# Expert down weights of a mixture-of-experts kernel: from one resident tile indexed by TensorE registers to a ring fetched per tile

## The chip, the cores and the metric

The kernel runs on one core of a Trainium2 chip. The metric is the device time of one execution in microseconds (us). The core has five engines with a queue of instructions each: TensorE (PE in the rows, its weight loads PEld), VectorE (DVE), ScalarE (ACT), GpSimd (POOL) and SyncE (SP), which only waits and issues DMAs. The engines signal to each other by semaphores. Sixteen DMA engines, shared by all queues, move data between DRAM (HBM) and the on-chip memory.

## The reference

4096 tokens of width 128 go through two macaron layers. The part that the change touches is the mixture of experts of layer 1, which is used twice; the rest is shortened to its names.

```python
def _expert(x, Wg, Wu, Wd):                      # Wg, Wu: (256, 128); Wd: (128, 256)
    return silu(x @ Wg.T) * (x @ Wu.T) @ Wd.T

def _L1_ffn_ref(x, Wg_s, Wu_s, Wd_s, Wg, Wu, Wd, Wr, rb):
    shared = _expert(x, Wg_s, Wu_s, Wd_s)
    probs = sigmoid(einsum('bsh,eh->bse', x, Wr) + rb)
    scores, idx = top_k(probs, 2)                # 2 of 8 experts per token
    cw = (one_hot(idx, 8) * scores[..., None]).sum(-2)
    out = shared
    for e in range(8):
        out = out + cw[..., e:e + 1] * _expert(x, Wg[e], Wu[e], Wd[e])
    return out

x = x + 0.5 * _L0_ffn_ref(layernorm(x), ...)     # quantized matmul
x = x + _L0_attn_ref(layernorm(x), ...)          # recurrent block and its own FFN
x = x + 0.5 * _L0_ffn_ref(layernorm(x), ...)
x = x + 0.5 * _L1_ffn_ref(layernorm(x), ...)     # pass 0
x = x + _L1_attn_ref(layernorm(x), ...)          # gated linear attention
x = x + 0.5 * _L1_ffn_ref(layernorm(x), ...)     # pass 1
```

All of it is in float32.

## The kernel before

The tokens are split into 8 units of 512. Each engine has one queue, written out by hand: a long list of calls such as `x_tensor(pe, p, s)`, in which the stages of different units alternate. The names' first letters are the stages: q is the quantized matmul, f and m the recurrent block with its FFN, r the router, e the shared expert, x the routed experts, c the adding of their results, g the linear attention, o the output.

**Routing.** For each unit GpSimd scatters its rows (token, score, destination), two per token, into regions of `rows_by_expert` in DRAM, one region per expert: 8 indirect DMAs per unit and pass (L795, 128 in all). VectorE works out, in five waves of units, two tables: `etab`, the expert of each tile, and `rtab`, the row at which the tile starts.

**Expert tiles.** A tile is 128 rows of one expert; a pass has 71 tiles (`NT`), two passes 142. Tile `j` of pass `p` has the number `g = 71 p + j`. Its way:

- SyncE loads its rows: `t_load_sync`, `tin` <- `rows_by_expert`, 65 KB, into a ring of 12 (`RING`); a slot is free when the result of the tile 12 before has been stored.
- SyncE loads the expert's gate and up weights: `t_weights_sync`, `twt` <- `moe_gu`, 256 KB, into a ring of 4 (`WRING`). It waits until the up matmuls of tile g-4 are done (`s_tgu`). For each chunk of up to 4 tiles (`CHUNK`) the row starts and the experts are read from the tables into SyncE's registers first, a TENSOR_LOAD each (`values_of`, L954).
- TensorE's step `s` (`x_tensor`) does, in this order: the down matmuls of tile s-5 (L1012), the transpose of tile s (L1018), the gate and up matmuls of tile s-2 (L1033). In float32 each matmul shows as two in the profile, so a tile has 4, 1 and 8 of them.
- ScalarE copies the transpose (`tint`, L1044), applies silu (`tsil`, L1051) and scales the result (`tout`, L1056); VectorE multiplies (`thidt`, L1072); GpSimd scatters the result into `rows_done` (L1083). Later SyncE fetches `rows_done` by units (`c_fetch_sync`, L1107).

**The down weights.** All nine experts' down weights (eight routed, one shared) lie in `e_dn` on chip, loaded by one DMA of 1152 KB at the start (L1388), ahead of 25 DMAs that fill `rows_by_expert` with zeros. For the down matmuls TensorE must know the tile's expert: once per chunk it waits for the table and reads up to four experts into its own registers (`values_of`, a TENSOR_LOAD), and each of a tile's two matmul calls has the address worked out from a register by a FUSED_REGOPS of TensorE's sequencer (the order prints it as ISA). The semaphores named below are `s_table` (tables ready), `s_thid` (thidt written), `s_ttc` and `s_tyc` (transpose and result copied out), `s_tdn` (down matmuls done), `s_tgu` (up matmuls done), `s_wt0` to `s_wt3` (weights landed, 16 per DMA), `s_in0` to `s_in11` (rows landed) and `s_st0` to `s_st11` (result of a slot stored).

Of the kernel before, what the change touches and what calls it, by code (L numbers as in the profile page):

```python
# [34 lines left out]
RING, TURNS, WRING = 12, 4, 4  # L35
# [45 lines left out]
def macaron_kernel(nc, x_in, wq64, cols_in, rows_in, l0_sq, l0_gu, l0_dn, l1_sq, moe_gu, moe_dn, moe_r,  # L81
                   consts_in, masks_in, rows_by_expert, rows_done, out):
    with ExitStack() as ctx:
        def sb(name, shape, dt=F32):
            return ctx.enter_context(nc.sbuf_tensor(name, shape, dt))
# [21 lines left out]
        e_dn = sb("e_dn", [P, E_ALL, IJ, P])  # L107
# [98 lines left out]
        twt = [sb(f"twt{k}", [P, 2, INNER]) for k in range(WRING)]  # L206
        tint = [sb(f"tint{k}", [P, P]) for k in range(TURNS)]
# [710 lines left out]
        def e_down_tensor(pe, u, p):  # L918
            pe.wait_ge(s_sh, IJ * n(u, p))
            for t in range(TILES):  # L920
                for j in range(IJ):
                    m = pe.matmul(bank[E_BANK][:, t * P:(t + 1) * P], ehid[u % 2][:, j, t * P:(t + 1) * P],  # L922
                                  e_dn[:, SHARED, j, :], start=(j == 0), stop=(j == IJ - 1))
            m.then_inc(s_sd, 1)
# [16 lines left out]
        row_at, expert_sp, expert_pe = {}, {}, {}  # L941
# [33 lines left out]
        def t_weights_sync(sp_, p, j):  # L975
            g = p * NT + j
            if chunk_at(j):
                sp_.wait_ge(s_table, WAVES * p + wave_of(j) + 1)
                expert_sp.update(values_of(ENG.SP, etab[p], chunk_at(j), E_ROUTED))
            if g >= WRING:  # L980
                sp_.wait_ge(s_tgu, g - WRING + 1)
            sp_.dma_start(twt[g % WRING][:, :, :], moe_gu[:, bass.ds(expert_sp[j], 1), :, :].rearrange("p e a n -> p (e a) n")
                          ).then_inc(s_wt[g % WRING], 16)

        def x_tensor(pe, p, s):
# [18 lines left out]
            if s >= LAG_DOWN and s - LAG_DOWN < NT:  # L1004
                j = s - LAG_DOWN
                g = p * NT + j
                if chunk_at(j):
                    pe.wait_ge(s_table, WAVES * p + wave_of(j) + 1)
                    expert_pe.update(values_of(ENG.PE, etab[p], chunk_at(j), E_ROUTED))
                pe.wait_ge(s_thid, g + 1)  # L1010
                for c in range(IJ):
                    m = pe.matmul(bank[b][:, P:2 * P], thidt[g % TURNS][:, c, :], e_dn[:, expert_pe[j], c, :],  # L1012
                                  start=(c == 0), stop=(c == IJ - 1))
# [5 lines left out]
            if s >= LAG_UP and s - LAG_UP < NT:  # L1019
# [9 lines left out]
                pe.wait_ge(s_wt[g % WRING], 16 * (g // WRING + 1))  # L1029
# [348 lines left out]
        def k_loads_sync(sp_):  # L1378
# [9 lines left out]
            sp_.dma_start(e_dn[:, :, :, :], moe_dn).then_inc(s_load2, 16)  # L1388
# [2040 lines left out]
```

## Time and profile before

| | |
|---|---|
| three runs | 826.81, 844.0, 845.75 us; median 844.0 |
| profiled execution | 829.95 us |
| its span, first to last instruction | 827.9 us |
| mean granted clock of TensorE | 0.921 of full speed |
| TensorE busy | 668.8 us, 81% |
| VectorE, ScalarE, GpSimd busy | 61%, 47%, 47% |
| moved by DMA | 100.96 MB, 122 GB/s in the mean |

The spans of pass 0's tiles and pass 1's tiles are about 195 to 489 us and 524 to 813 us. In a row of the grouped view stand the line, engine, operation and names (out<-in), the count, then busy time and the mean of one in ns, then the engine's idle time just ahead of such instructions and what ended it. "issue" means that nothing the profile shows ended the wait, or that it was over more than 1 us before. Durations of a TensorE matmul overlap with the next one's, so the distance of starts tells the rate.

### The profile page before, as it was taken

To read this page: it belongs to the slowest core of one execution; us is meant where nothing else is said; L and a number is where in the kernel's file an instruction comes from. 1 tells how busy PE (TensorE), PEld (TensorE's weight loads), DVE (VectorE), ACT (ScalarE), POOL (GpSimd) and SP (SyncE) were. 2 spreads that over 40 slices of the span, in tenths; PEclk is the share of its full clock that TensorE was granted. 3 is DMA by queue.
4 is the path that set the end of the run, shared out by engine and by line. 5 is a ranking of instruction groups with operands and counts; after the bars stand their busy time and mean duration, and the time that the engine had idled before them with its cause. 6 is when DMAs were issued, how large, how long until landed. Compare 5 with 4: busy or idle time off the path is not lost.

```text
span 827.9 us, 14395 instructions
## 1 busy us (share of the span) xinstructions
PE 668.8 (81%) x4168; PEld 526.5 (64%) x4168; DVE 504.8 (61%) x1724; ACT 391.2 (47%) x984; POOL 386.0 (47%) x411
## 2 busy tenths in 40 slices
PE   0679999988989888686958997787997798567885
PEld 0335556555666777575956876566976797446774
DVE  5956877899764653362348878667554655352245
ACT  2479878885656325232426362541563135222441
POOL 3425424386465565554434073535445432544453
PEclk9789999999999889897989999998997799778997
DMA  9991000013123346463672011322422343234687
GB/s 348 410 410 43 1 2 0 1 37 91 43 82 101 106 108 182 120 173 108 190 245 76 29 61 55 93 72 73 127 81 81 83 123 90 80 96 126 188 264 277
DMA packets 60124, 100.96 MB, mean 122 GB/s; under 512 B 10288, under 2 KB 28592, under 8 KB 59792
## 3 DMA queue, kind: packets, MB, share of 16 engines
q1 hardware_dynamic: 50832, 81.52, 32.3%
q0 software_dynamic: 8640, 17.84, 6.2%
q8 instruction: 35, 0.57, 0.3%
q10 hardware_dynamic: 576, 0.69, 0.2%
q14 instruction: 41, 0.34, 0.1%
HBM read 61.79 MB, written 38.23 MB: 121 GB/s over the span
## 4 chain that ended last, share of the span: by engine, by line
PE 55%; DVE 13%; issue 12%; ACT 8%; another core or an unknown queue 7%; DMA 2%; POOL 2%; SPq 1%; ACTq 0%; DVEq 0%; POOLq 0%
PE bank L1033 14%; PE bank L1012 7%; PE bank L1240 5%; PE bank L483 3%; PE bank L307 3%; PE bank L897 3%; PE bank L908 2%; PE bank L636 2%; PE bank L922 2%; PE bank L650 2%; PE bank L1018 2%; PE bank L312 1%; PE bank L665 1%; ACT xx L352 1%
## 5 line engine op out<-in xcount | busy, mean ns | idle before, releaser
L1033 PE MATMUL bank<-tint,twt 128*128 128x128 f32 x1136 | 166.4, 293 | 15.7 <-issue 8.5
L795 POOL DMA_INDIRECT rows_by_expert<-xx,sidx x128 | 125.4, 980 | 101.0 <-DVE xx L776 65.6
L1033 PEld LDWEIGHTS bank<-tint,twt 128*128 128x128 f32 x1136 | 152.3, 208 | 18.3 <-issue 9.4
L1083 POOL DMA_INDIRECT rows_done<-tout,tin x98 | 95.8, 978 | 122.8 <-ACT tout L1056 105.0
L1012 PE MATMUL bank<-e_dn,thidt 128*128 x568 | 99.1, 299 | 49.7 <-issue 36.5
L1012 PEld LDWEIGHTS bank<-e_dn,thidt 128*128 128x128 f32 x568 | 82.8, 205 | 76.4 <-issue 76.3
L1072 DVE TENSOR_TENSOR thidt<-tsil,bank 128x256 f32<-128x256 f32 x142 | 58.9, 419 | 113.6 <-ACT tsil L1051 85.3
L1051 ACT ACTIVATE tsil<-bank 128x256 f32<-128x256 f32 x142 | 54.7, 385 | 106.5 <-PE bank L1033 70.1
L1044 ACT ACTIVATE tint<-bank 128x128 f32<-128x128 f32 x142 | 39.2, 277 | 137.9 <-PE bank L1018 77.4
L1240 PE MATMUL bank<-bufA,bufB 128*128 128x128 f32 x448 | 64.0, 291 | 7.7 <-issue 3.4
L1083 POOL DMA_INDIRECT rows_done<-tout,tdst x44 | 43.6, 991 | 56.8 <-ACT tout L1056 37.9
L1240 PEld LDWEIGHTS bank<-bufA,bufB 128*128 128x128 f32 x448 | 58.5, 203 | 14.4 <-issue 9.7
L1056 ACT ACTIVATE tout<-bank,tin 128x128 f32<-128x128 f32 x142 | 51.9, 366 | 3.8 <-PE bank L1012 3.8
L1018 PE MATMUL bank<-consts,tin 128*128 128x128 f32 x142 | 41.0, 290 | 4.0 <-DMA tin<-rows_by_expert 3.4
L922 PE MATMUL bank<-e_dn,ehid 128*128 128x128 f32 x256 | 35.4, 293 | 10.3 <-issue 9.7
L908 PE MATMUL bank<-xtr,s_gu 128*128 128x512 f32 x64 | 35.3, 634 | 9.5 <-issue 5.4
L922 PEld LDWEIGHTS bank<-e_dn,ehid 128*128 128x128 f32 x256 | 33.2, 208 | 12.0 <-issue 11.0
L897 PE MATMUL bank<-xtr,s_gu 128*128 128x512 f32 x64 | 34.5, 622 | 5.2 <-DVE x L928 2.6
L916 DVE TENSOR_TENSOR ehid<-egate,bank 128x512 f32<-128x512 f32 x32 | 21.9, 683 | 22.9 <-remote 17.1
L636 PE MATMUL bank<-ut,w_gu 128*128 128x512 f32 x64 | 33.8, 609 | 2.3 <-ACT gate L643 1.4
L650 PE MATMUL bank<-ut,w_gu 128*128 128x512 f32 x64 | 33.3, 601 | 2.0 <-DVE hid L659 2.0
L1257 DVE TENSOR_TENSOR bufA<-bufA,tseg 128x256 f32<-128x256 f32 x56 | 23.8, 424 | 17.4 <-PE bank L1240 8.2
(269 smaller groups left out, 1374.9 us busy)
## 6 DMA issues: line engine op xcount, KB each, us to landing
twt<-moe_gu SPq DMA_DIRECT2D x142, 256.0 KB
rows_by_expert<-tout SPq DMA_DIRECT2D x25, 715.0 KB, 20.3
tin<-rows_by_expert SPq DMA_DIRECT2D x142, 65.0 KB
hid<-rows_done SPq DMA_DIRECT2D x12, 512.0 KB, 3.6
x<-x_in SPq DMA_DIRECT2D x8, 256.0 KB, 6.2
rows_by_expert<-xx,sidx POOLq DMA_INDIRECT x128
out<-x SPq DMA_DIRECT2D x8, 256.0 KB
rows_done<-tout,tin POOLq DMA_INDIRECT x98
```

What stands on the lines that cost most here:

```text
L795: pool.indirect_dma_start(out=rows_by_expert, out_offset=bass.IndirectOffsetOnAxis(ap=sidx[h][:, k:k + 1], axis=0), in_=xx[h][:, r, t, :], ...
L897: pe.matmul(bank[E_BANK][:, :], s_gu[:, 0, j * P:(j + 1) * P], xtr[u % 2][:, :], start=True, stop=True).then_inc(s_sg, 1)
L908: pe.matmul(bank[E_BANK][:, :], s_gu[:, 1, j * P:(j + 1) * P], xtr[u % 2][:, :], start=True, stop=True).then_inc(s_su, 1)
L922: m = pe.matmul(bank[E_BANK][:, t * P:(t + 1) * P], ehid[u % 2][:, j, t * P:(t + 1) * P], e_dn[:, SHARED, j, :], start=(j == 0), stop=(j = ...
L1012: m = pe.matmul(bank[b][:, P:2 * P], thidt[g % TURNS][:, c, :], e_dn[:, expert_pe[j], c, :], start=(c == 0), stop=(c == IJ - 1))
L1018: pe.transpose(bank[b][:, 0:P], tin[g % RING][:, 0:D], ident).then_inc(s_tt, 1)
L1033: m = pe.matmul(bank[UP_BANKS[p][j]][:, c * P:(c + 1) * P], weights[:, c * P:(c + 1) * P], tint[g % TURNS][:, :], start=True, stop=True)
L1051: act.activation(tsil[g % TURNS][:, :], bank[UP_BANKS[p][j]][:, 0:INNER], ACT.Silu).then_inc(s_tsil, 1)
L1056: act.activation(tout[:, g % RING, :], bank[IO_BANKS[p][j + LAG_DOWN]][:, P:2 * P], ACT.Copy, scale=tin[g % RING][:, ROW_SCORE:ROW_SCORE + ...
L1072: dve.tensor_tensor(thidt[g % TURNS][:, :, :].rearrange("p j c -> p (j c)"), tsil[g % TURNS][:, :], bank[UP_BANKS[p][j]][:, INNER:2 * INNE ...
L1083: pool.indirect_dma_start(out=rows_done, out_offset=bass.IndirectOffsetOnAxis(ap=dst, axis=0), in_=tout[:, g % RING, :], in_offset=None).t ...
L1240: m = pe.matmul(gb(u, lv % 2)[:, c * P:(c + 1) * P], bufB[h][:, c * P:(c + 1) * P], bufA[h][:, c * P:(c + 1) * P], start=True, stop=True)
```

## The change

`e_dn` goes. The shared expert's down weights stay resident in a tile of their own (`s_dn`). A routed tile's down weights are fetched by SyncE right behind its up weights, 128 KB, into a ring of eight (`twd`, `DRING`), with one more wait ahead of the pair (the down matmuls of tile g-8 done). Both transfers count on the same semaphore, so the up matmuls wait for 32 in place of 16 per turn. TensorE's down matmuls read `twd` at a fixed address; its table loads and registers go.

```diff
@@ -32,7 +32,7 @@
 REGION = TOKENS + P
 ROW = D + 2
 ROW_DST, ROW_SCORE = D, D + 1
-RING, TURNS, WRING = 12, 4, 4
+RING, TURNS, WRING, DRING = 12, 4, 4, 8
 CHUNK = 4
 LEVELS = 7
 LN_EPS, RMS_EPS, Q_EPS = 1e-5, 1e-6, 1e-6
@@ -104,7 +104,7 @@
         w_dn = sb("w_dn", [P, HJ, P])
         a_sq = sb("a_sq", [P, 5, P])
         s_gu = sb("s_gu", [P, 2, INNER])
-        e_dn = sb("e_dn", [P, E_ALL, IJ, P])
+        s_dn = sb("s_dn", [P, IJ, P])
         w_r = sb("w_r", [P, E_ROUTED])
         wq = sb("wq", [P, P])
         masks = sb("masks", [P, (LEVELS - 1) * 256 + GROUP], U8)
@@ -204,6 +204,7 @@
         tdst = sb("tdst", [P, RING], I32)
         tout = sb("tout", [P, RING, P])
         twt = [sb(f"twt{k}", [P, 2, INNER]) for k in range(WRING)]
+        twd = [sb(f"twd{k}", [P, IJ, P]) for k in range(DRING)]
         tint = [sb(f"tint{k}", [P, P]) for k in range(TURNS)]
         tsil = [sb(f"tsil{k}", [P, INNER]) for k in range(TURNS)]
         thidt = [sb(f"thidt{k}", [P, IJ, P]) for k in range(TURNS)]
@@ -920,7 +921,7 @@
             for t in range(TILES):
                 for j in range(IJ):
                     m = pe.matmul(bank[E_BANK][:, t * P:(t + 1) * P], ehid[u % 2][:, j, t * P:(t + 1) * P],
-                                  e_dn[:, SHARED, j, :], start=(j == 0), stop=(j == IJ - 1))
+                                  s_dn[:, j, :], start=(j == 0), stop=(j == IJ - 1))
             m.then_inc(s_sd, 1)
 
         def e_add_vector(dve, u, p):
@@ -938,7 +939,7 @@
         IO_BANKS = [[(1, 2)[s % 2] if s < SWITCH else (6, 7)[s % 2] for s in range(STEPS)],
                     [5 if s < TAIL else (5, 0)[s % 2] for s in range(STEPS)]]
         TOP_ROW = E_ROUTED * REGION + (E_ROUTED - 1) * P
-        row_at, expert_sp, expert_pe = {}, {}, {}
+        row_at, expert_sp = {}, {}
 
         def wave_of(j):
             return max(w for w in range(WAVES) if WAVE_START[w] <= j)
@@ -979,7 +980,11 @@
                 expert_sp.update(values_of(ENG.SP, etab[p], chunk_at(j), E_ROUTED))
             if g >= WRING:
                 sp_.wait_ge(s_tgu, g - WRING + 1)
+            if g >= DRING:
+                sp_.wait_ge(s_tdn, g - DRING + 1)
             sp_.dma_start(twt[g % WRING][:, :, :], moe_gu[:, bass.ds(expert_sp[j], 1), :, :].rearrange("p e a n -> p (e a) n")
+                          ).then_inc(s_wt[g % WRING], 16)
+            sp_.dma_start(twd[g % DRING][:, :, :], moe_dn[:, bass.ds(expert_sp[j], 1), :, :].rearrange("p e c n -> p (e c) n")
                           ).then_inc(s_wt[g % WRING], 16)
 
         def x_tensor(pe, p, s):
@@ -1004,12 +1009,9 @@
             if s >= LAG_DOWN and s - LAG_DOWN < NT:
                 j = s - LAG_DOWN
                 g = p * NT + j
-                if chunk_at(j):
-                    pe.wait_ge(s_table, WAVES * p + wave_of(j) + 1)
-                    expert_pe.update(values_of(ENG.PE, etab[p], chunk_at(j), E_ROUTED))
                 pe.wait_ge(s_thid, g + 1)
                 for c in range(IJ):
-                    m = pe.matmul(bank[b][:, P:2 * P], thidt[g % TURNS][:, c, :], e_dn[:, expert_pe[j], c, :],
+                    m = pe.matmul(bank[b][:, P:2 * P], thidt[g % TURNS][:, c, :], twd[g % DRING][:, c, :],
                                   start=(c == 0), stop=(c == IJ - 1))
                 m.then_inc(s_tdn, 1)
             if s < NT:
@@ -1026,7 +1028,7 @@
                     pe.wait_ge(s_xq, 2 * UNITS)
                 elif p == 0 and j:
                     pe.wait_ge(s_xl, UNITS)
-                pe.wait_ge(s_wt[g % WRING], 16 * (g // WRING + 1))
+                pe.wait_ge(s_wt[g % WRING], 32 * (g // WRING + 1))
                 pe.wait_ge(s_ttc, g + 1)
                 weights = twt[g % WRING][:, :, :].rearrange("p a n -> p (a n)")
                 for c in range(2 * IJ):
@@ -1385,7 +1387,7 @@
             sp_.dma_start(w_r[:, :], moe_r).then_inc(s_load, 16)
             sp_.dma_start(a_sq[:, :, :], l1_sq).then_inc(s_load2, 16)
             sp_.dma_start(s_gu[:, :, :], moe_gu[:, SHARED, :, :]).then_inc(s_load2, 16)
-            sp_.dma_start(e_dn[:, :, :, :], moe_dn).then_inc(s_load2, 16)
+            sp_.dma_start(s_dn[:, :, :], moe_dn[:, SHARED, :, :]).then_inc(s_load2, 16)
             sp_.wait_ge(s_pool_const, 1)
             for e in range(E_ALL):
                 rows_e = P * ZERO_ROWS * (ZERO_PARTS if e < E_ROUTED else 1)
```

Two places in the order of instructions show it. The first is TensorE's queue at the end of step 5 of pass 0, with the down matmuls of tile 0, the transpose of tile 5 and the up matmuls of tile 3. Before:

```order
L307 MATMUL bank<-wq,qit 128x128 x3
L954 TENSOR_LOAD etab [waits s_table,s_ttc]
L1012 ISA [waits s_thid]
L1012 MATMUL bank<-e_dn,thidt 128x128
L1012 ISA
L1012 MATMUL bank<-e_dn,thidt 128x128
L1018 MATMUL bank<-consts,tin 128x128 [waits s_in5]
L1033 MATMUL bank<-tint,twt 128x128 [waits s_ttc,s_wt3,s_thid]
```

After the change the same stretch of TensorE's queue (lines have moved by one or two):

```order
L308 MATMUL bank<-wq,qit 128x128 x3
L1014 MATMUL bank<-twd,thidt 128x128 [waits s_thid,s_ttc]
L1014 MATMUL bank<-twd,thidt 128x128
L1020 MATMUL bank<-consts,tin 128x128 [waits s_in5]
L1035 MATMUL bank<-tint,twt 128x128 [waits s_ttc,s_wt3,s_thid]
```

The table load and both ISA rows are gone, and the wait for `s_thid` stands on the matmul itself; no matmul has changed its place. Over the whole queue 38 loads and 284 ISA rows go.

The second place is SyncE's queue at tile 61 of pass 1 (its up weights, and the rows of tile 62), with buffer numbers. Before:

```order
L954 TENSOR_LOAD etab1 [waits s_table]
L982 ISA [waits s_tgu]
L982 DMA twt0<-moe_gu 128x512
L973 ISA [waits s_st1]
L973 DMA tin1<-rows_by_expert 128x130
```

After the change, at the same tile:

```order
L955 TENSOR_LOAD etab1 [waits s_table]
L985 ISA [waits s_tdn,s_tgu]
L985 DMA twt0<-moe_gu 128x512
L987 ISA
L987 DMA twd4<-moe_dn 128x256
L974 ISA [waits s_st1]
L974 DMA tin1<-rows_by_expert 128x130
```

A DMA and its ISA now stand between the up weights and the next tile's rows, and the wait names `s_tdn` too. This comes 142 times; otherwise SyncE's queue is as it was.

## Rows read from the trace of the kernel before

**Rows 1.** The page, busy time, share of span and instructions by engine.

```profile
PE 668.8 (81%) x4168; PEld 526.5 (64%) x4168; DVE 504.8 (61%) x1724; ACT 391.2 (47%) x984; POOL 386.0 (47%) x411
```

**Rows 2.** The page, chain of work that ended last, by engine.

```profile
PE 55%; DVE 13%; issue 12%; ACT 8%; another core or an unknown queue 7%; DMA 2%; POOL 2%; SPq 1%; ACTq 0%; DVEq 0%; POOLq 0%
```

**Rows 3.** Groups by line, TensorE; columns: count | busy, mean ns | idle before.

```profile
L1033 PE MATMUL bank<-tint,twt 128*128 128x128 f32 x1136 | 166.4, 293 | 15.7 <-issue 8.5 <-DVE thidt L1072 6.9 <-DVE x L672 0.3
...
L1012 PE MATMUL bank<-e_dn,thidt 128*128 x568 | 99.1, 299 | 49.7 <-issue 36.5 <-ACT tint L1044 6.9 <-DVE thidt L1072 5.4
```

**Rows 4.** Line L954; ns min/median/max, first and last start in us.

```profile
L954 SPq TENSOR_LOAD <-etab x38: 13/866/1044, 195.4 to 802.7; - x38
L954 PEldq TENSOR_LOAD <-etab x38: 310/1000/1609, 226.1 to 812.1; - x38
```

**Rows 5.** Line L1012, TensorE's sequencer.

```profile
L1012 PEldq FUSED_REGOPS  x284: 46/46/46, 226.7 to 813.5; - x142
```

**Rows 6.** A load, and first and last idle behind loads; start, us, what, [idle].

```profile
L954 PEldq TENSOR_LOAD <-etab x1: 1000/1000/1000, 341.7 to 341.7; - x1
...
345.12 0.27 PE L1012 MATMUL bank<-e_dn,thidt 128*128 x1 [1.24 <-issue]
...
812.83 0.71 PE L1012 MATMUL bank<-e_dn,thidt 128*128 x4 [0.96 <-DVE thidt L1072]
```

**Rows 7.** Timeline of SyncE, 402 to 410 us.

```profile
402.16 0.33 SPq L982 DMA_DIRECT2D twt<-moe_gu  x1
402.68 0.33 SPq L973 DMA_DIRECT2D tin<-rows_by_expert  x1
```

**Rows 8.** Timeline of TensorE, 402 to 410 us, transposes of two tiles.

```profile
404.90 0.27 PE L1018 MATMUL bank<-consts,tin 128*128 128x128 f32 x1
...
406.35 0.27 PE L1018 MATMUL bank<-consts,tin 128*128 128x128 f32 x1
```

**Rows 9.** Line L982 in 307:326, 394:414, 764:784, 784:806 (columns as rows 4).

```profile
L982 SPq DMA_DIRECT2D twt<-moe_gu x10: 184/333/467, 306.7 to 325.0; - x10
...
L982 SPq DMA_DIRECT2D twt<-moe_gu x10: 332/333/681, 394.0 to 410.9; - x10
...
L982 SPq DMA_DIRECT2D twt<-moe_gu x10: 18/333/491, 763.7 to 782.0; - x10
...
L982 SPq DMA_DIRECT2D twt<-moe_gu x12: 17/333/333, 784.5 to 804.3; - x12
```

**Rows 10.** SyncE's waits in the same stretches: us in total, times, longest.

```profile
SPq L982 <- PE bank L1033: 2.6, 3, 1.2
...
SPq L982 <- PE bank L1033: 2.5, 2, 1.8
...
SPq L982 <- PE bank L1033: 4.9, 4, 1.6
...
SPq L982 <- PE bank L1033: 2.3, 3, 1.4
```

**Rows 11.** A stretch: length, busy (count) of PE, PEld, DVE, ACT, POOL, clock, DMA share, GB/s.

```profile
784.00:806.00 22.00, 19.25 (x158) 17.70 (x157) 8.94 (x28) 9.84 (x34) 11.49 (x13) 1.00 0.84 249
```

**Rows 12.** Timeline of TensorE, 427 to 431 us.

```profile
429.84 1.41 PE L1033 MATMUL bank<-tint,twt 128*128 128x128 f32 x5 [5.59 <-issue]
```

**Rows 13.** DMA issues (KB, us to landing), and GpSimd's scatters (columns as rows 4).

```profile
e_dn<-moe_dn SPq DMA_DIRECT2D x1, 1152.0 KB, 12.0
...
L795 POOL DMA_INDIRECT rows_by_expert<-xx,sidx x128: 952/958/1410, 164.8 to 750.5; - x128
```

**Rows 14.** Timeline of all engines, 626 to 634 us.

```profile
626.06 1.06 PE L1033 MATMUL bank<-tint,twt 128*128 128x128 f32 x8
...
627.60 0.96 POOL L795 DMA_INDIRECT rows_by_expert<-xx,sidx  x1 [0.30 <-issue]
...
632.87 0.38 ACT L1051 ACTIVATE tsil<-bank 128x256 f32<-128x256 f32 x1 [2.56 <-remote]
...
633.72 0.58 PE L1012 MATMUL bank<-e_dn,thidt 128*128 x1 [5.81 <-issue]
```

## Prediction

> **What bounds the kernel now.** I read the busy shares first. TensorE is busy for 668.8 of 827.9 us, 81%, and nothing else passes 64% [rows 1]. The chain of work that ended last comes second: TensorE 55%, and 12% "issue", time in which an engine waited for nothing that the profile shows [rows 2]. So TensorE sets the time, and 159 us (827.9 - 668.8) lie idle on it. The third view, grouped by line, shows where the change touches that idle time: the down matmuls of the expert tiles (L1012) have 49.7 us of idle time just ahead of them, 36.5 of it "issue"; the up matmuls (L1033), twice as many, have 15.7 [rows 3]. The last views are the instructions of TensorE's sequencer, and SyncE's queue in the dense stretches of tiles.
>
> **What it removes on TensorE.** Each chunk of up to four tiles has one TENSOR_LOAD that fetches the tiles' experts into registers: 38 in two passes, 1.00 us in the median [rows 4]. Each tile has two FUSED_REGOPS (the address, "ISA" in the order), 284 of 46 ns [rows 5]. All go. What did they cost? The sequencer runs ahead of the array, and a load costs only what is left when the queue runs dry. I followed all 38 on the timeline. Behind 23 the next down matmul starts with at most 0.1 us of idle time; behind 15 TensorE idles, 14.9 us in all, the first at 345.12 (1.24 us; its load stands at 341.7), the last at 812.83 (0.96) [rows 6]. A load can explain no more than its own length and the regop behind it, some 1.1 us; with each idle capped there 10.0 us are left. Bounds: nothing, if another wait ends at the same moment (four of the 15 are ended by VectorE's thidt, as the last one is), and 14.9. I take 7, nearer to the cap, since the other eleven end with no other wait named.
>
> The Trainium skill, "DMA: Bandwidth & Descriptors", section "Latency and other measured facts", puts the floor of a `tensor_load` at about 600 ns. The row says 1000 here, so the trace disagrees upward; by the page's figure the cap would be 0.7 us, the 10.0 would become 7.5 (an estimate), and the sum below would end 1.8 us later.
>
> The 284 FUSED_REGOPS are 284 x 0.046 = 13.1 us if all were open. They are sequencer work under a queue that still holds matmuls, and only show after a dry queue; between nothing and 13.1 I take 2, near the lower bound, because the matmul's mean is 299 ns at L1012 and 293 at L1033, which has no regops [rows 3].
>
> **What it adds on SyncE.** Each tile gets a second fetch. In SyncE's queue a fetch of weights and the next of rows start 0.52 us apart [rows 7]: regop, move, issue. So 142 x 0.52 = 74 us go into SyncE's queue, and that is hidden where SyncE waits for TensorE to free the ring of up weights. Where tiles stand thick it does not wait much. TensorE does a tile in 1.45 us there (406.35 - 404.90) [rows 8]. SyncE needs two fetches and a half of a table load (0.87 us each [rows 4]), 2 x 0.52 + 0.44 = 1.48 us: level with TensorE. Afterwards it needs 2.00. The thick stretches that I found, their tiles (fetches of up weights [rows 9]) and SyncE's waits for the ring there [rows 10]:
> - 307 to 326: 10 x 0.52 = 5.2, against 2.6 of waits: 2.6 over
> - 394 to 414: 5.2 against 2.5: 2.7 over
> - 764 to 784: 5.2 against 4.9: 0.3 over
> - 784 to 806: 12 x 0.52 = 6.2 against 2.3: 3.9 over
>
> That is 9.5 us by which SyncE would fall behind. Bounds: 9.5, if every bit of it reaches TensorE, and nothing, if the rows already fetched into the ring of twelve and the weights in the ring of four outlast each stretch. I take 6, nearer to the upper end, because these loads are placed close to their use.
>
> **What it adds on the DMA engines.** 142 x 128 KB, 18.6 MB more on 101. In the thickest stretch the engines move 249 GB/s at a share of 0.84 [rows 11], so about 296 at a full share; 131 KB at 296 GB/s are 0.44 us per tile. The matmul at L1033 now waits for both transfers (32 in place of 16). That delay counts only where weights are last already. I see one such place: the idle of 5.59 us ahead of L1033 at 429.84 [rows 12], just after SyncE had fetches of finished rows to issue ahead of the weights. There I add a slot and a transfer, 0.52 + 0.44, 1 us. Elsewhere the lower bound is nothing, the upper one 42 tiles x 0.44 = 18.5 us in the four stretches; I take nothing there, since TensorE's idle time at L1033 is 15.7 us in all and 6.9 of that waits for VectorE [rows 3].
>
> **What costs nothing.** The new wait of SyncE on s_tdn is for the down matmuls of tile g-8; in TensorE's order these stand ahead of the up matmuls of tile g-4, for which the same instruction waits already (s_tgu). Behind it in SyncE's queue stand the rows of later tiles, but they would wait no longer than now. The 1152 KB load at the start becomes 128 KB; it is covered by the time until the first scatter into the zeroed rows, at 164.8 us, long after that load and the fills behind it [rows 13]. If this cover were gone, the start would gain the transfer time of 1 MB, 3.5 us at 296 GB/s. The shared expert reads the same numbers from a smaller tile; its matmuls don't change.
>
> **The sum.** The profiled execution took 829.95 us, its span 827.9 and 2.05 around it. 829.95 - 7 - 2 + 6 + 1 = 828. The three runs shown are 826.81, 844.0 and 845.75; their median, 844.0, stands 14 us above the profiled execution. My sum is for an execution like the profiled one, and the range takes in that spread.
>
> **Rivals.**
>
 Against it speaks the largest kind of case: ahead of 633.72 TensorE idles for 5.81 us, but ScalarE's silu, which needs the up matmuls that ended by 627.12, starts only at 632.87. TensorE's signal arrived 5.7 us late, while GpSimd's scatters ran back to back (one of them at 627.60) [rows 14]. No register is at work there. It needs 17 us of net gain to count as faster, 24 with the 7 of losses: most of the 36.5.
>
> *Slower: the second fetch makes weights the last wait in all thick stretches.* Then each of the 42 tiles there costs a slot and a transfer, 42 x (0.52 + 0.44) = 40 us, less the 12.3 us of waits that SyncE has there [rows 9, 10], 28 in all: 829.95 + 28 - 9 = 849. For it: SyncE's 2.00 us per tile against TensorE's 1.45, and a share of 0.84 before anything is added. Against it: 12 rows and 4 weights are fetched ahead, and the thick stretches hold 42 of 142 tiles. It decides when the second fetch lands later than the ring's reserve, a share of the engines near 1 throughout a stretch. The Trainium skill, on the same page, section "Rules for kernel authors", speaks for this side: at least 1 MiB per DMA, and many small transfers should be made one large one. The change does the reverse, one load of 1152 KB for 142 of 128 KB. No row here shows what that costs once the transfers are hidden.
>
> *No change at all:* the idle behind the loads is filled by the next wait, and SyncE's slots fit into its waits: 829.95, 830.
>
> **How the numbers follow.** Chances: the sum with its own range of 818 to 838, 0.45; no change at all, 0.17; faster by the register path, wholly or for the most part, 0.20; slower by the second fetch, 0.18. About 2% is what a measurement of this kernel can tell from no change; so faster 0.20, same 0.62, slower 0.18. With all gains at their bounds and no loss the time would be 829.95 - 28 = 802; with no gain and all losses at their bounds, 829.95 + 9.5 + 18.5 + 1 = 859. Eight times in ten: 812 to 849, which leaves out the far part of the faster rival and the last 10 us of the slower end, and holds the runs' own spread.
>
> **What would show it.** No TENSOR_LOAD and no FUSED_REGOPS on TensorE; the "issue" idle at the down matmuls lower by 7 to 10 us and not by 36 (if by 36, the faster rival holds); late signals during GpSimd's scatters as before. 142 fetches of twd by SyncE, each 0.52 us behind that of twt; SyncE's waits for the ring in the four stretches near zero. New or longer idle time ahead of the transposes (L1018 now) or the up matmuls between 394 and 414 and between 784 and 806, 6 or 7 us in all; if it is over 20 us, the slower rival holds. The prediction is wrong if TensorE's idle time ends more than 17 us from 159 at the same busy time.

## The result and the profile after

The changed kernel took 844.46 us in the median of ten runs, the kernel before 832.62 us in the median of ten on the same chip: a ratio of 1.013, 95% interval 1.0076 to 1.0184. The ratio counts only executions within 1.5% of the fastest of their kernel; the slower ones, which both kernels have, are left out. The kernel is slower by 1.3%, some 11 us. 828 was predicted, no change or slightly faster.

The profiled execution of the changed kernel took 840.03 us, 10.1 more than the one of before. Its page, with busy time by engine and the chain that ended last:

```profile
PE 670.0 (80%) x4168; PEld 528.6 (63%) x4168; DVE 505.0 (60%) x1724; ACT 390.7 (47%) x984; POOL 386.3 (46%) x411
...
PE 41%; DVE 13%; issue 13%; another core or an unknown queue 10%; SPq 9%; ACT 7%; DMA 4%; POOL 2%; POOLq 0%; ACTq 0%; DVEq 0%
```

TensorE's busy time is what it was (670.0 against 668.8 in [rows 1]); its idle time went from 159.1 to 837.9 - 670.0 = 167.9 us. In the chain SyncE (SPq) went from 1% [rows 2] to 9%: a queue that only issues DMAs now sets the time in places. The three groups of the expert tiles (columns as [rows 3]):

```profile
L1035 PE MATMUL bank<-tint,twt 128*128 128x128 f32 x1136 | 167.8, 293 | 26.6 <-issue 18.1 <-DVE thidt L1074 8.2
L1014 PE MATMUL bank<-twd,thidt 128*128 128x128 f32 x568 | 96.2, 295 | 28.6 <-issue 16.6 <-DVE thidt L1074 8.3 <-ACT tint L1046 2.8
L1020 PE MATMUL bank<-consts,tin 128*128 128x128 f32 x142 | 42.1, 297 | 18.5 <-DMA tin<-rows_by_expert 16.5 <-issue 2.0
```

The idle time ahead of the down matmuls fell by 21.1 us (49.7 in [rows 3]), that ahead of the up matmuls rose by 10.9 (15.7 there). The new wait is at the transposes, 18.5 us where 4.0 stood before, 16.5 of it for a tile's rows to land. One such place on TensorE's timeline:

```profile
795.07 0.61 PE L1014 MATMUL bank<-twd,thidt 128*128 128x128 f32 x4
798.73 0.48 PE L1020 MATMUL bank<-consts,tin 128*128 128x128 f32 x1 [3.04 <-DMA tin<-rows_by_expert]
799.00 1.92 PE L1035 MATMUL bank<-tint,twt 128*128 128x128 f32 x8
```

SyncE's timeline says why these rows came so late (the row loads at 788.47 are two, the second at 790.03):

```profile
788.47 1.89 SPq L974 DMA_DIRECT2D tin<-rows_by_expert  x2
790.87 0.06 SPq L985 DMA_DIRECT2D twt<-moe_gu  x1
791.12 0.33 SPq L987 DMA_DIRECT2D twd<-moe_dn  x1
791.68 0.33 SPq L985 DMA_DIRECT2D twt<-moe_gu  x1
792.20 0.33 SPq L987 DMA_DIRECT2D twd<-moe_dn  x1
793.74 0.33 SPq L985 DMA_DIRECT2D twt<-moe_gu  x1
794.26 0.33 SPq L987 DMA_DIRECT2D twd<-moe_dn  x1
794.78 0.33 SPq L974 DMA_DIRECT2D tin<-rows_by_expert  x1
```

Between the rows of one tile and of the next stand six fetches of weights, three of them new; two of these are 0.52 us behind their partner. The rows go out at 794.78, 0.9 us before TensorE runs out of work at 795.7, and its transpose starts 3.95 us after they went out, with the DMA engines at a share of 0.87 (the first row below). This stall costs more than its length: the eight up matmuls behind it take 1.92 us in place of 1.06 [rows 14]. The rows of two stretches (columns as [rows 11]) show the granted clock at half, 0.50, right behind 3 us in which TensorE did almost nothing:

```profile
796.00:799.00 3.00, 0.27 (x2) 0.28 (x2) 0.11 (x1) 0.00 (x0) 0.96 (x1) 0.96 0.87 266
799.00:801.00 2.00, 2.00 (x11) 2.00 (x11) 0.16 (x1) 0.33 (x2) 0.00 (x0) 0.50 0.86 252
```

### The profile page after: what moved, and what is told of

It is laid out like the page before. It is cut to its first block, busy times and chain, and to the rows that moved or that the text cites. A ratio compares the mean times of both kernels' runs of the same rounds, so it can differ in the third digit from the quotient of the medians.

```text
span 837.9 us, 14633 instructions
## 1 busy us (share of the span) xinstructions
PE 670.0 (80%) x4168; PEld 528.6 (63%) x4168; DVE 505.0 (60%) x1724; ACT 390.7 (47%) x984; POOL 386.3 (46%) x411
## 4 chain that ended last, share of the span: by engine, by line
PE 41%; DVE 13%; issue 13%; another core or an unknown queue 10%; SPq 9%; ACT 7%; DMA 4%; POOL 2%; POOLq 0%; ACTq 0%; DVEq 0%
PE bank L1035 8%; PE bank L1242 4%; PE bank L1014 4%; PE bank L484 3%; PE bank L308 3%; DMA tin<-rows_by_expert 2%; PE bank L637 2%; SPq L955 2%; SPq L985 2%; SPq L974 2%; SPq L987 2%; PE bank L923 2%; PE bank L909 2%; PE bank L651 2%
## 5 line engine op out<-in xcount | busy, mean ns | idle before, releaser
L1035 PE MATMUL bank<-tint,twt 128*128 128x128 f32 x1136 | 167.8, 293 | 26.6 <-issue 18.1
L1014 PE MATMUL bank<-twd,thidt 128*128 128x128 f32 x568 | 96.2, 295 | 28.6 <-issue 16.6
L1014 PEld LDWEIGHTS bank<-twd,thidt 128*128 128x128 f32 x568 | 83.7, 206 | 49.8 <-issue 39.6
L1242 PEld LDWEIGHTS bank<-bufA,bufB 128*128 128x128 f32 x448 | 60.3, 209 | 12.9 <-issue 10.0
L1020 PE MATMUL bank<-consts,tin 128*128 128x128 f32 x142 | 42.1, 297 | 18.5 <-DMA tin<-rows_by_expert 16.5
L923 PE MATMUL bank<-s_dn,ehid 128*128 128x128 f32 x256 | 37.4, 303 | 10.6 <-issue 7.5
L923 PEld LDWEIGHTS bank<-s_dn,ehid 128*128 128x128 f32 x256 | 35.3, 217 | 11.7 <-issue 8.2
L1020 PEld LDWEIGHTS bank<-consts,tin 128*128 128x128 f32 x142 | 21.7, 153 | 23.2 <-DMA tin<-rows_by_expert 19.2
L1259 DVE TENSOR_TENSOR bufA<-bufA,tseg 128x256 f32<-128x256 f32 x56 | 23.8, 426 | 19.7 <-remote 10.8
L637 PE MATMUL bank<-ut,w_gu 128*128 128x512 f32 x64 | 33.8, 609 | 2.3 <-ACT gate L644 1.3
## 6 DMA issues: line engine op xcount, KB each, us to landing
rows_by_expert<-tout SPq DMA_DIRECT2D x25, 715.0 KB, 20.1
```

The lines of the kernel that those rows point to most:

```text
L637: pe.matmul(bank[M_BANK][:, :], w_gu[:, 0, j * P:(j + 1) * P], ut[u % 2][:, :], start=True, stop=True).then_inc(s_fg, 1)
L1020: pe.transpose(bank[b][:, 0:P], tin[g % RING][:, 0:D], ident).then_inc(s_tt, 1)
L1035: m = pe.matmul(bank[UP_BANKS[p][j]][:, c * P:(c + 1) * P], weights[:, c * P:(c + 1) * P], tint[g % TURNS][:, :], start=True, stop=True)
L1242: m = pe.matmul(gb(u, lv % 2)[:, c * P:(c + 1) * P], bufB[h][:, c * P:(c + 1) * P], bufA[h][:, c * P:(c + 1) * P], start=True, stop=True)
```

## The experiments

Each set of runs stood on one chip together with the kernel before. Its median was 846.49 us beside the first set, 835.91 beside the second, 835.76 beside the third and 846.92 beside the last run, so ratios are compared, not times; the interval of a difference of two (+-) is the root of the sum of their squares. Two theories stand against each other throughout: the loss is SyncE's time per tile, or it is the second transfer itself (bytes, or a later landing). Beside them: how large the gain on TensorE is. Several kernels leave something out of the computation, as said with each, and serve for timing alone.

**Half of the change: no registers, no fetch.** In the kernel before:

```diff
-                if chunk_at(j):
-                    pe.wait_ge(s_table, WAVES * p + wave_of(j) + 1)
-                    expert_pe.update(values_of(ENG.PE, etab[p], chunk_at(j), E_ROUTED))
...
-                    m = pe.matmul(bank[b][:, P:2 * P], thidt[g % TURNS][:, c, :], e_dn[:, expert_pe[j], c, :],
+                    m = pe.matmul(bank[b][:, P:2 * P], thidt[g % TURNS][:, c, :], e_dn[:, j % E_ROUTED, c, :],
```

> The kernel before with its resident down weights, but TensorE takes expert j mod 8 for tile j at a fixed address: no table loads and no registers on TensorE, and no fetch of down weights either. The choice of the expert is left out, so the numbers are those of other experts. It is the gain half of the change alone. Theory A (the registers cost what the change's trace shows: idle time at the down matmuls 49.7 to 28.6 us, 21 us less): about 812 against 833 for the kernel before, a ratio of 0.975, and idle time at the down matmuls of 25 to 32 us. Theory B (the prediction's sum, 9 us): about 824, ratio 0.99, and the rest of the 21 us turns up as longer idle time at the up matmuls.

Measured: 0.9867 [0.9802, 0.9932], a gain of 11 us (+-5), nearer to B. Its profile has neither theory's idle times:

```profile
L1030 PE MATMUL bank<-tint,twt 128*128 128x128 f32 x1136 | 164.0, 290 | 20.5 <-issue 11.5 <-DVE thidt L1069 8.6 <-DVE x L672 0.3
L1009 PE MATMUL bank<-e_dn,thidt 128*128 128x128 f32 x568 | 96.2, 293 | 41.2 <-issue 41.2
L1015 PE MATMUL bank<-consts,tin 128*128 128x128 f32 x142 | 40.8, 289 | 5.0 <-issue 2.4 <-DMA tin<-rows_by_expert 2.1 <-DMA twt<-moe_gu 0.5
```

Without any register TensorE still has 41.2 us of "issue" idle time ahead of the down matmuls. So most of the 36.5 us of [rows 3] is not the registers', and most of the 21.1 us that vanished there after the change did not come from them. The likely reading is that a tile that is late at its transpose has nothing left to wait for at its down matmuls; no run tests it.

**One DMA in place of two.** Gate, up and down weights lie side by side in DRAM, and the rings in one tile, so that 384 KB go in one DMA:

```diff
-            sp_.dma_start(twt[g % WRING][:, :, :], moe_gu[:, bass.ds(expert_sp[j], 1), :, :].rearrange("p e a n -> p (e a) n")
-                          ).then_inc(s_wt[g % WRING], 16)
-            sp_.dma_start(twd[g % DRING][:, :, :], moe_dn[:, bass.ds(expert_sp[j], 1), :, :].rearrange("p e c n -> p (e c) n")
+            a = 1 if down_at(g) else 0
+            sp_.dma_start(twa[:, a:a + 3, g % WRING, :], moe_w[:, bass.ds(expert_sp[j], 1), a:a + 3, :].rearrange("p e a n -> p (e a) n")
                           ).then_inc(s_wt[g % WRING], 16)
```

> The changed kernel with gate, up and down weights of an expert side by side in DRAM, and one DMA of 384 KB per tile in place of 256 and 128 KB. The bytes, the rings, the waits and the place in SyncE's queue are the same; one slot of SyncE per tile is gone. Theory A (SyncE's slots are the loss): the idle time at the transposes that rows end falls from 16.5 us to under 6, and the time is 820 or less, 20 to 25 us under the changed kernel (844), ratio to the kernel before 0.985 or less. Theory B (the bytes, or the up matmuls' wait for 384 KB, are the loss): it stays within 5 us of 844, ratio 1.01.

Measured: 0.9919 [0.9877, 0.9961], nearer to A (0.985) than to B (1.01), with an interval that holds neither. The wait for rows fell to 9.0 us, not under 6:

```profile
L1021 PE MATMUL bank<-consts,tin 128*128 128x128 f32 x142 | 41.2, 291 | 12.8 <-DMA tin<-rows_by_expert 9.0 <-issue 3.8
```

All bytes are still moved; 1.013 - 0.992 = 2.1%, 18 us (+-6), came back with one slot of SyncE per tile. What is left over the fixed address, 0.5% (4 us, +-7), is what the bytes can claim here. This version is faster than the changed kernel and than the one before.

**The slot without the bytes.** The second fetch takes one partition, and TensorE reads resident weights:

```diff
-            sp_.dma_start(twd[g % DRING][:, :, :], moe_dn[:, bass.ds(expert_sp[j], 1), :, :].rearrange("p e c n -> p (e c) n")
+            sp_.dma_start(twd[g % DRING][0:1, :, :], moe_dn[0:1, bass.ds(expert_sp[j], 1), :, :].rearrange("p e c n -> p (e c) n")
...
-                    m = pe.matmul(bank[b][:, P:2 * P], thidt[g % TURNS][:, c, :], twd[g % DRING][:, c, :],
+                    m = pe.matmul(bank[b][:, P:2 * P], thidt[g % TURNS][:, c, :], s_dn[:, c, :],
```

> The changed kernel with the second fetch cut to one partition, 1 KB in place of 128 KB; TensorE reads the shared expert's resident down weights for every tile, so the routed experts' down weights are left out of the result. All 142 slots in SyncE's queue and all waits stay, the 18.6 MB go. Theory A (slots): as slow as the changed kernel, 840 to 844, ratio 1.01, idle time at the transposes ended by rows above 12 us. Theory B (bytes): back to the time of the fixed address without fetches, about 815, ratio 0.98, and that idle time near the 3.4 us of before.

Measured: 1.0051 [1.0009, 1.0093], and 12.2 us of waiting for rows:

```profile
L1020 PE MATMUL bank<-consts,tin 128*128 128x128 f32 x142 | 41.8, 296 | 15.6 <-DMA tin<-rows_by_expert 12.2 <-DMA twd<-moe_dn 2.4 <-issue 0.8
```

Against the fixed address that is 1.8%, 15 us (+-7), with 142 slots and hardly a byte, nearer to A. The slots are most of the loss. The other 0.8% (+-0.7) up to the changed kernel is just clear of nothing, so the bytes may have a share; the next kernel, with all the bytes and on the same chip, stands only 0.35% (+-0.6) above this one.

**Fewer table loads on SyncE.** `CHUNK` 8 in place of 4 in the changed kernel.

> The changed kernel with chunks of up to 8 tiles in place of 4, so SyncE reads its two tables about half as often: some 36 of its 76 loads of 0.87 us go, 0.2 us per tile in thick stretches. TensorE has no loads any more. Theory A (SyncE's queue is the bound in thick stretches): 5 to 9 us faster than the changed kernel, 836 to 839, ratio 1.004. Theory B (bytes or waits for landing): no change, 844, ratio 1.013.

Measured: 1.0086 [1.0038, 1.0135], not to be told from the changed kernel. The run settles nothing, since its premise was wrong. A load's duration, changed kernel (38 per table) and this one (20), columns as [rows 4]:

```profile
L955 SPq TENSOR_LOAD <-etab x38: 10/866/1038, 194.5 to 811.8; - x38
```

```profile
L955 SPq TENSOR_LOAD <-etab x20: 283/1667/1905, 196.8 to 820.5; - x20
```

38 x 0.87 and 20 x 1.67 are both 33 us: in the median a load costs some 0.2 us per value that it reads, and half as many loads of twice the size free nothing. The Trainium skill, "Runtime: NRT & Kernel Launch", section "Instruction fetch mechanics", gives about 200 ns per register; these rows agree.

**The changed kernel once more.**

> The changed kernel once more, so that the kernels of this set stand against it on one chip. Every theory expects the ratio to the kernel before that it had, 1.013, between 1.008 and 1.018.

Measured: 1.0142 [1.0028, 1.0256].

**Meant to keep the loads without the registers, and the registers without the loads.** Both in the kernel before: the first has only the last pair of lines of the first diff above; the second loads four experts once per pass and uses them in turn.

```diff
-                if chunk_at(j):
+                if j == 0:
...
-                    m = pe.matmul(bank[b][:, P:2 * P], thidt[g % TURNS][:, c, :], e_dn[:, expert_pe[j], c, :],
+                    m = pe.matmul(bank[b][:, P:2 * P], thidt[g % TURNS][:, c, :], e_dn[:, expert_pe[j % len(chunk_at(0))], c, :],
```

> The kernel before with TensorE's 38 table loads kept, but fixed addresses for the down matmuls (expert j mod 8 for tile j, so the choice of the expert is left out): the 284 FUSED_REGOPS go, the loads stay. The fixed address without loads had a ratio of 0.987 to the kernel before, a gain of 11 us. Theory A (the prediction's split, loads 7 of 9): most of the gain is not there, ratio 0.995 to 1.000. Theory B (the registers in the address, and the waits that stand on the FUSED_REGOPS in place of the matmul, carry the gain): ratio 0.985 to 0.990.

> The kernel before with TensorE's registers kept and its table loads taken away but for one per pass: the four registers of the first chunk serve all tiles in turn (expert of tile j mod 4 for tile j, so the choice of the expert is left out), and all 284 FUSED_REGOPS stay. The counterpart of the run that kept the loads and had fixed addresses (ratio 0.990; without either 0.987). Theory A (the prediction's split: loads 7 of 9 us): most of the gain is here, ratio 0.988 to 0.992. Theory B (registers and the waits that stand on the FUSED_REGOPS carry it, loads 3 us of 11): ratio 0.993 to 1.000.

Measured: 0.9903 [0.9842, 0.9964] for the first, 0.9932 [0.9883, 0.9980] for the second. Neither kernel is what its expectation calls it, so they do not split the gain. The trace of the first has no TENSOR_LOAD and no FUSED_REGOPS on TensorE: as no address uses the values, the loads are gone too, and 34 semaphore instructions of 51 ns stand in their place. The trace of the second has 2 loads and 16 FUSED_REGOPS, not 284: the addresses of four registers that serve a whole pass are worked out once. The rows of TensorE's sequencer (columns as [rows 4]), first kernel, then second:

```profile
L954 PEldq EVENT_SEMAPHORE  x34: 51/51/51, 252.4 to 798.8; - x34
```

```profile
L954 PEldq TENSOR_LOAD <-etab x2: 343/432/522, 225.7 to 552.5; - x2
...
L1012 PEldq FUSED_REGOPS  x16: 46/46/46, 226.3 to 577.7; - x16
```

So both are, but for these few instructions, the half change once more. Three kernels without loads and registers stand at 0.987, 0.990 and 0.993; together, each weighted by its interval, that is 0.991 (+-0.003), a gain of 8 us (+-3). How it divides between loads and registers no run shows. Counted from 0.991 in place of 0.987, the costs above get some 3 us smaller: 12 us (+-5) for the slots without the bytes, 1 us (+-5) for one DMA with all of them. What follows is counted from 0.991.

**Where the slots cost.** The second fetch everywhere but at the 42 tiles of the four thick stretches, and (without the "not" in the first line) there alone; the other tiles read the shared expert's resident weights.

```diff
+        def fetched(g):
+            return not (21 <= g <= 30 or 50 <= g <= 59 or g >= 120)
...
+            if fetched(g):
+                sp_.dma_start(twd[g % DRING][:, :, :], moe_dn[:, bass.ds(expert_sp[j], 1), :, :].rearrange("p e c n -> p (e c) n")
```

> The changed kernel without the second fetch at the 42 tiles of the prediction's four thick stretches (tiles 21 to 30, 50 to 59 and 120 to 141 of 142); these take the shared expert's resident down weights, so their own are left out of the result. 100 fetches are left. Theory A (the prediction's place: the loss lies in the four stretches alone): as the fixed address without fetches, ratio 0.985 to 0.990. Theory B (SyncE's slots cost wherever tiles follow each other, above all between 350 and 375 and at the start of pass 1, which the prediction left out): ratio 0.997 to 1.005, with idle time at the transposes of tiles 36 to 46 as in the changed kernel (5 us) and none after tile 120.

> The complement: the second fetch only at the 42 tiles of the four thick stretches, the other 100 take the shared expert's resident down weights (their own are left out of the result). Theory A (loss in the four stretches alone): ratio 1.008 to 1.015, as the changed kernel. Theory B (loss elsewhere too): ratio 0.993 to 1.003, with idle time at the transposes after tile 126 as in the changed kernel (6 us) and none at tiles 36 to 46.

Measured: 0.9945 [0.9894, 0.9997] with the 100 fetches outside, 1.0040 [0.9977, 1.0102] with the 42 inside. Against 0.991 that is 0.4% (3 us, +-5) and 1.3% (11 us, +-6), together 14 of the 19 us that the whole fetch costs (1.013 - 0.991 = 2.2%, +-5). Neither theory's bounds hold fully: the 42 fetches inside, 30% of all, cost more than half, and whether the others cost anything is not certain from these intervals.

**SyncE's time freed, with both fetches and all bytes kept.** The fetches of the changed kernel read from fixed addresses, without SyncE's table of experts and the wait for it; `twd` is fetched in the same way as `twt`:

```diff
-            if chunk_at(j):
-                sp_.wait_ge(s_table, WAVES * p + wave_of(j) + 1)
-                expert_sp.update(values_of(ENG.SP, etab[p], chunk_at(j), E_ROUTED))
...
-            sp_.dma_start(twt[g % WRING][:, :, :], moe_gu[:, bass.ds(expert_sp[j], 1), :, :].rearrange("p e a n -> p (e a) n")
+            sp_.dma_start(twt[g % WRING][:, :, :], moe_gu[:, j % E_ROUTED, :, :]
```

> The changed kernel with SyncE's fetches of up and down weights from fixed addresses (expert j mod 8 for tile j, so the choice of the expert is left out): both fetches of every tile, all bytes, rings and waits stay, but SyncE's 38 loads of the table of experts (0.87 us each, 33 us in all, 0.22 us per tile) and the register instruction ahead of each fetch go. The run with chunks of 8 was meant to do this and did not: a load took 1.67 us for twice the values. Theory A (what costs is SyncE's time per tile, 2.0 us against TensorE's 1.45 in the thick stretches): 1.7 us or less per tile, so a good half of the loss goes, ratio 0.995 to 1.004. Theory B (the second DMA itself costs, in the DMA engines or by landing later, whatever SyncE's time): ratio 1.010 to 1.016, as the changed kernel.

Measured: 0.9919 [0.9884, 0.9954]: more came back than A expected. 284 DMAs, 37 MB of up and 19 MB of down weights, and the up matmuls' wait for both are all still there. SyncE's time per tile is less, by 38 loads, 284 FUSED_REGOPS and as many MOVEs in all, and 2.1% of the time (18 us, +-5) is gone. The wait for the table that goes with them stands ahead of the first row load of each wave all the same; beyond that only the order differs in which the experts' weights are read. That tells the two theories apart. The wait for rows is down from 16.5 to 5.2 us:

```profile
L1017 PE MATMUL bank<-consts,tin 128*128 128x128 f32 x142 | 41.1, 291 | 11.6 <-DMA tin<-rows_by_expert 5.2 <-issue 4.9 <-DMA twd<-moe_dn 1.5
```

Not every stall goes. The tile shown above at 798.73 (tile 133) waits 2.8 us at its transpose here too, and 2.7 with one DMA, so that stall is not one that SyncE's time alone makes.

How fast SyncE gets through the last tiles shows in the fetches of up weights from 784 to 819 us (columns as [rows 4]); of the changed kernel, of that with the small second fetch, of that with fixed addresses for SyncE, and of that without fetches:

```profile
L985 SPq DMA_DIRECT2D twt<-moe_gu x15: 3/332/333, 784.4 to 814.2; - x15
```

```profile
L985 SPq DMA_DIRECT2D twt<-moe_gu x15: 3/332/338, 785.9 to 817.5; - x15
```

```profile
L982 SPq DMA_DIRECT2D twt<-moe_gu x12: 328/374/1407, 785.6 to 807.0; - x12
```

```profile
L982 SPq DMA_DIRECT2D twt<-moe_gu x12: 6/332/642, 785.6 to 805.3; - x12
```

From first to last that is 29.8 / 14 = 2.13 us per tile in the changed kernel, 21.4 / 11 = 1.95 with fixed addresses, 19.7 / 11 = 1.79 without fetches, and 1.80 in the kernel before [rows 9]. With the small fetch the window ends before the last tiles; from its fetch of tile 130 (800.2 us) to that of tile 141, the last (824.1 us), it is 2.17, where the changed kernel has 2.12.

**Two versions with one DMA.** Both drop the wait for `s_tdn`, which TensorE's order implies; the first also issues 24 row loads one fetch earlier (tiles 38 to 46 and 127 to 141):

```diff
-            if g >= DRING:
-                sp_.wait_ge(s_tdn, g - DRING + 1)
...
-            t_weights_sync(sp_, 1, j)
-            t_load_sync(sp_, 1, k)
+            t_load_sync(sp_, 1, k)
+            t_weights_sync(sp_, 1, j)
```

> A version from the runs so far: one DMA of 384 KB per tile, without SyncE's wait for the down matmuls of tile g-8 (TensorE works in order, so the wait for the up matmuls of tile g-4 holds it already; one semaphore instruction of 0.06 us less per tile), and the row loads of tiles 38 to 46 and 127 to 141 one fetch of weights earlier in SyncE's queue, 24 loads. One DMA alone had 0.992, no fetch at all 0.987. Theory A (rows issued too late are what is left of the cost): idle time at the transposes under 6 us in place of 12.8, ratio 0.985 to 0.990. Theory B (the rows' own wait for their slot of the ring then holds up the weights behind it): idle time turns up at the up matmuls, ratio 0.992 or more.

> The version with one DMA of 384 KB per tile and without the second wait, with the row loads in their old places. Both theories on the slots: SyncE's queue is 142 x 0.06 = 9 us shorter in all, 0.06 of some 1.5 us per tile, so within 3 us of the version with one DMA: ratio 0.988 to 0.993. If the wait itself had held up the fetches, 0.985 or less.

Measured: 1.0005 [0.9969, 1.0042] with the rows first, 0.9950 [0.9903, 0.9996] without that. The first did what was asked of it and lost: the wait for rows is gone (1.2 us), and the idle time stands at the up matmuls, as B has it.

```profile
L1033 PE MATMUL bank<-tint,twa 128*128 128x128 f32 x1136 | 166.6, 293 | 32.6 <-issue 16.9 <-DVE thidt L1072 14.5 <-DVE x L672 1.2
...
L1019 PE MATMUL bank<-consts,tin 128*128 128x128 f32 x142 | 41.3, 292 | 5.9 <-issue 4.7 <-DMA tin<-rows_by_expert 1.2
```

Here another order of the full queue only moved the wait. The wait for `s_tdn` was worth nothing that can be measured. Of all kernels that compute the reference, the one with one DMA per tile is the fastest by its ratio (0.992), with the one of 0.995 beside it; their intervals overlap.

## Why the prediction was wrong

828 lies 16 us under the 844.46, which is still within the stated 812 to 849, a range that was to hold the runs' spread. The change itself moved the time by +11 us where the sum has -2.

**The gain: right in size, its split not tested.** 7 for the loads and 2 for the registers were taken, 9 together; 8 (+-3) were measured for both. The 2 us were read from the matmuls' mean duration, which shows only what happens inside a tile's row of matmuls, and no run shows the two apart. The 1000 ns of a load do not disagree with the floor that the prediction cites, since they lie above it; the shortest load, 310 ns [rows 4], does. The faster rival, that all 36.5 us of "issue" come from the registers, is refuted: 41.2 us stand there without any. For the late signals named in its place nothing was tried; why TensorE waits there stays open.

**The step that failed: "I take 6" for SyncE's slots, bounded by 9.5.** The whole cost of the fetch is 19 us (+-5), where 6 and 1 were taken. With the slots alone 12 us (+-5) stand, and 18 (+-6) come back where one slot per tile goes and all bytes stay: two to three times the 6. The mechanism was the one described, a slot of 0.52 us per tile in a queue that is level with TensorE where tiles stand thick; the size of that term was off. How long TensorE took from the first up matmul of one tile to that of another, worked out from the starts of the up matmuls in the traces (eight per tile, in order):

| tiles | before | fixed address, no fetch | changed | changed, again | small second fetch | one DMA | fetches from fixed addresses |
|---|---|---|---|---|---|---|---|
| 21 to 31 | 24.2 | 23.5 | 28.8 | 27.5 | 24.0 | 23.5 | 24.5 |
| 31 to 36 | 20.5 | 20.3 | 13.9 | 14.3 | 20.1 | 20.7 | 20.0 |
| 50 to 60 | 19.8 | 19.5 | 22.2 | 22.3 | 22.3 | 20.2 | 19.6 |
| 120 to 130 | 18.1 | 18.4 | 20.8 | 20.4 | 20.2 | 18.4 | 17.7 |
| 130 to 141 | 21.6 | 21.5 | 26.6 | 26.6 | 26.3 | 24.7 | 25.2 |
| 70 to 78 | 93.2 | 100.9 | 98.1 | 98.2 | 106.2 | 101.2 | 96.6 |

Three of the four stretches lose in the three profiles whose second slot has a register's address (the changed kernel twice, the small second fetch): 2.4, 2.7 and 5.0 us in the changed one. Predicted were 2.7, 0.3 and 3.9. The first stretch loses 4.6 in the changed kernel and gives it all back in the next five tiles, which wait for something else anyway. So the sum over the stretches is 10.1 where 9.5 was called the most, and 6 taken. With one DMA, or with SyncE's registers gone, the second and third stretch lose 0.4 us at most, but the last one still 3.1 and 3.6 of the 5.0. There either is enough, the slots with hardly a byte (4.7) or the bytes without the slots; whether the second is the transfer itself or the queue as it is left, the runs don't tell.

At the third stretch the error is in the subtraction: SyncE's waits were set against the slots one for one. They are gone there and in the last stretch, as predicted, though not in the first two (waits for the up matmuls in the changed kernel, 307 to 328 and 394 to 416; in 764 to 786 and 786 to 818 there are none):

```profile
SPq L985 <- PE bank L1035: 1.7, 1, 1.7
```

```profile
SPq L985 <- PE bank L1035: 1.8, 2, 1.2
```

But where 4.9 us of waits stood [rows 10], 2.7 were lost all the same. The likely reason is that a wait early in a stretch pays for no slot late in it; a stall can also cost TensorE's clock, as at 799 us. The other 9 us or so of the cost have no place that one profile shows: from tile 70, the last of pass 0, to tile 78 alone the first five kernels of the table differ by 13 us, in no order that follows the slots. Part of it may lie there; that is not shown.

**The DMA engines: small, as said, though not shown at 1 us.** One DMA with all bytes stands 1 us (+-5) above no fetch at all; against the small fetch the changed kernel has 7 us (+-6) more. The place to which the 1 us was put, the up matmuls at 429.84 (tile 62), has 5.6 us of idle time in the kernel before, 6.1 and 7.2 in the two profiles of the changed one.

**What costs nothing** held where it could be seen: the wait for `s_tdn` changes nothing that can be measured. It is not in the same instruction, though, as the prediction has it: SyncE's queue has 134 semaphore instructions more, of 17 ns in the median.

**The rivals.** The slower one gave 849 and is the nearest to the 844.46. Its mechanism was half right: SyncE's slots outrun the reserve, in most of the thick stretches, but what comes last is mostly the rows of the tile behind the second fetch in the queue, not the weights, and the transfer's 0.44 us per tile is at most the smaller part of the cost. So its number is near in part by luck: it takes 28 us of loss where 19 (+-5) were measured, from a profile 3 us under the median. The prediction's own mark tells the same: new idle time at the transposes and the up matmuls of the two stretches that it names (tiles 50 to 59 and 130 to 141) is 11 us in the changed kernel, more than the 6 or 7 expected and under the 20 that was to speak for this rival. Over the whole kernel it is 14.5 + 10.9 = 25.4.

**A mark that misled.** "Issue" idle time at the down matmuls lower by 7 to 10 us was to show the gain. It fell by 19.9, yet it stands at 41.2 in the kernel that has the gain alone. Idle time at one line measures which wait comes last, not what was taken away.

The Trainium skill, "DMA: Bandwidth & Descriptors", section "Issuing engines are not separate DMA queues", calls the sequencer time that it takes to start a DMA usually small relative to the DMA. Here it is not: 0.52 us per slot against an estimate of 0.44 us for the 128 KB [rows 7, 11], and it is mostly the slot that costs. The rule of the same page's "Rules for kernel authors" to make one large transfer of several holds here, for that reason: the runs show 2.1%, though no transfer came near 1 MiB.

## What to carry to other kernels

A DMA can be paid twice, in bytes and in its slot on the queue that issues it; where that queue's time per tile is level with the engine it feeds, one more small DMA delays whatever stands behind it, here the next tile's rows, and joining two transfers took that back here at the same number of bytes. To size such a step, compare the queue's time per tile with the consumer's, stretch by stretch, and do not count a wait in one place as room for a slot in another. To see what a removed cost was worth, take it away alone and time it; idle time at a line moves. And look into the queues of the kernel that was to show it: what no instruction uses any more may have gone too.

## What was not expected of the hardware

- A table load into registers costs some 0.2 us per value in the median: 0.87 us for four and 1.67 for eight on SyncE. Grouping eight instead of four per load saved nothing.
- All of TensorE's table loads and register instructions together, 38 of 1.00 us and 284 of 46 ns [rows 4, 5], were worth 8 us (+-3).
- 3.04 us of waiting at 795.7 us were followed by a granted clock of 0.50, the lower of the two levels (1.2 GHz), and eight matmuls took 1.92 us instead of 1.06.
